# The two attention layers' factors are made inside their attention stages

### What is the reference?

```python
def _L0_gnn_ref(x, adj, W_seq, a1, a2, W_out, b_out):
    seq = (x @ W_seq).reshape(N, H, DH)
    score1 = jnp.einsum('nhd,d->hn', seq, a1)
    score2 = jnp.einsum('nhd,d->hn', seq, a2)
    scores = score1[:, :, None] + score2[:, None, :]
    scores = jax.nn.leaky_relu(scores, negative_slope=ALPHA)
    scores = scores + (1.0 - adj)[None, :, :] * MASK_VAL
    attn = jax.nn.softmax(scores, axis=-1)
    hidden = jnp.einsum('hij,jhd->ihd', attn, seq).reshape(N, D_IN)
    ...
```

### What was edited?

`heads_factors` is gone. Both attention stages make `fac` at their head. The largest value over the partitions comes from TensorE (turn `top`, reduce on VectorE, put it on a diagonal, multiply by ones) in place of GpSimd's all-reduce. In `heads_attend`, TensorE turns the score rows in four pieces, ScalarE copies them and SyncE stores them, behind the first `seq` loads; `keep` waits for the first group's `seq` loads. In `norm_project`, four more products per tile give the rows directly, and they are stored at that stage's end; `heads_attend_halves` loads its first `arow` before `seq`.

```diff
-def heads_factors(pr, c, scores, fac, arow_dram, H):
-    ...
 def heads_attend(pr, c, scores, fac, seq_dram, arow_dram, hid_dram, H, DH, keep):
     ...
         def _(pool):
+            for b in range(4):
+                pool.wait_ge(seq_loaded[b], 16 * (NT // 4))
             keep(pool)
     ...
             for j in range(4):
                 load_seq(0, j)
+            sp.wait_ge(rows_done, 4)
+            sp.dma_start(arow_dram[0:H, :], rows).then_inc(arow_stored, 16)
+            load_next(0, range(4, 8))
+            sp.wait_ge(arow_stored, 16)
             load_arow(0)
             load_arow(1)
-            load_next(0, range(4, NT))
+            load_next(0, range(8, NT))
             load_next(1, range(4))
     ...
+            def weights():
+                act.wait_ge(work_done, 1)
+                nc.scalar.activation(fac[:, 0], work[0], ACT.Exp)
+                nc.scalar.activation(fac[:, 1], work[0], ACT.Exp, scale=0.2).then_inc(fac_done, 1)
+            def ends():
+                act.wait_ge(work_done, 2)
+                nc.scalar.activation(fac[:, 2], work[2], ACT.Exp, scale=0.8)
+                nc.scalar.activation(fac[:, 3], work[1], ACT.Exp, scale=-0.8).then_inc(fac_done, 1)
+                act.wait_ge(shift_done, 1)
+            def copy_rows(k):
+                act.wait_ge(rows_turned, k + 1)
+                nc.scalar.copy(rows[:, 4 * P * k:4 * P * (k + 1)], turned_rows[k]).then_inc(rows_done, 1)
             act.sem_inc(sums_read, BANKS)
+            weights()
+            for k in range(4):
+                copy_rows(k)
+            ends()
     ...
+            def factors():
+                a, b = scores[:, 0], scores[:, 1]
+                largest = wide[:].unsqueeze(1).broadcast_to([P, NT, H])
+                nc.vector.tensor_reduce(top[:], b.rearrange("p t h -> p h t"), AX.X, ALU.max).then_inc(top_done, 1)
+                nc.vector.tensor_scalar(fac[:, 4], b, -1.0, None, ALU.mult)
+                nc.vector.tensor_scalar(fac[:, 5], b, STEEP, None, ALU.mult).then_inc(shift_done, 1)
+                dve.wait_ge(top_turned, 1)
+                nc.vector.tensor_reduce(most[:], turned_top[:], AX.X, ALU.max).then_inc(order_top, 1)
+                dve.wait_ge(order_top, 1)
+                nc.vector.tensor_scalar(corner[:], c["id32"][0:H, 0:H], most[:, 0:1], None, ALU.mult).then_inc(corner_done, 1)
+                dve.wait_ge(wide_done, 1)
+                nc.vector.tensor_tensor(work[0], b, largest, ALU.subtract).then_inc(work_done, 1)
+                nc.vector.tensor_tensor(work[1], a, largest, ALU.add).then_inc(order_top, 1)
+                ...
             dve.sem_inc(all_read, BANKS_ALL)
+            factors()
+            dve.wait_ge(fac_done, 1)
     ...
+            def turn_top():
+                pe.wait_ge(top_done, 1)
+                nc.tensor.transpose(turned_top, top[:], c["id32"][:]).then_inc(top_turned, 1)
+            def widen_top():
+                pe.wait_ge(corner_done, 1)
+                nc.tensor.matmul(wide, c["ones32"][0:H, :], corner[:], start=True, stop=True).then_inc(wide_done, 1)
+            def turn_rows(k):
+                for v in range(4):
+                    ins = nc.tensor.transpose(turned_rows[k][:, cols(v, P)], scores[:, 0, 4 * k + v, :], c["id32"][:])
+                ins.then_inc(rows_turned, 1)
+            turn_top()
+            turn_rows(0)
+            widen_top()
+            for k in range(1, 4):
+                turn_rows(k)
 def heads_attend_halves(pr, c, scores, fac, seq_dram, arow_dram, hid_dram, H, DH):
     ...
+            load_arow(0)
             for j in range(4):
                 load_seq(0, j)
-            load_arow(0)
             load_arow(1)
     ...
+            weights()
+            ends()
             act.wait_ge(a_loaded[0], 16)
     ...
+            factors()
             dve.sem_inc(sums_read, TH)
+            dve.wait_ge(fac_done, 1)
     ...
+            turn_top()
+            widen_top()
             for r in range(ROUNDS):
                 round_of(r)
 def norm_project(..., seq_dram, arow_dram, scores, H, DH):
     ...
+            for half in range(2):
+                sp.wait_ge(seq_done, NT // 2 * (half + 1))
+                sp.dma_start(arow_dram[0:H, cols(half, N // 2)], arows[:, cols(half, N // 2)]).then_inc(arow_stored, 16)
             sp.wait_ge(adj_loaded, 16 * 4)
+            sp.wait_ge(arow_stored, 32)
     ...
                 for k in range(KC):
-                    ins = nc.tensor.matmul(sc[t % 2][:, 0:2 * H], hT[t % 2][:, k, :], wa[:, k, :], start=(k == 0), stop=(k == KC - 1))
+                    nc.tensor.matmul(sc[t % 2][:, 0:2 * H], hT[t % 2][:, k, :], wa[:, k, :], start=(k == 0), stop=(k == KC - 1))
+                for k in range(KC):
+                    ins = nc.tensor.matmul(sc[t % 2][0:H, P:2 * P], wa[:, k, 0:H], hT[t % 2][:, k, :], start=(k == 0), stop=(k == KC - 1))
                 ins.then_inc(proj_done, 1)
     ...
                 nc.scalar.copy(scores[:, :, t, :], sc[t % 2][:, 0:2 * H].rearrange("p (v h) -> p v h", v=2))
+                nc.scalar.copy(arows[:, cols(t, P)], sc[t % 2][0:H, P:2 * P])
                 nc.scalar.copy(seq[t % 2][:], proj[t % 2][:]).then_inc(seq_done, 1)
```

More of the change, by code:

```diff
@@ L148, in _ @@
             nc.gpsimd.memset(c["ones16"][:], 1.0)
+            nc.gpsimd.memset(c["ones32"][:], 1.0)
             nc.gpsimd.memset(c["zero16"][:], 0.0)
@@ L487, in heads_attend @@
-def heads_attend(pr, c, fac, seq_dram, arow_dram, hid_dram, H, DH, keep):
+def heads_attend(pr, c, scores, fac, seq_dram, arow_dram, hid_dram, H, DH, keep):
     nc = pr.nc
@@ L510, in heads_attend @@
         y = [pr.sb(f"y{u}", [P, NT, DH]) for u in range(2)]
-        acc = [pr.ps(f"acc{k}", [P, PER, 2, W]) for k in range(BANKS)]
-        acc_all = [pr.ps(f"acc_all{k}", [P, PER_ALL, PARTS, W]) for k in range(BANKS_ALL)]
+        top_done, shift_done, top_turned, corner_done, wide_done, work_done, fac_done, order_top = (pr.sem(n) for n in (
+            "top_done", "shift_done", "top_turned", "corner_done", "wide_done", "work_done", "fac_done", "order_top"))
+        top, most, corner = pr.sb("top", [P, H]), pr.sb("most", [H, 1]), pr.sb("corner", [H, H])
+        work = (S[0][:, :, 0, 0:H], S[0][:, :, 1, 0:H], S[1][:, :, 0, 0:H])
+        rows = arow[1][0:H, :]
+        room = [pr.ps(f"room{k}", [P, 4 * P]) for k in range(BANKS + 1)]
+        acc = [room[k][:, 0:PER * 2 * W].rearrange("p (t v w) -> p t v w", v=2, w=W) for k in range(BANKS)]
+        turned_rows = [r[0:H, :] for r in room]
+        room_all = [pr.ps(f"room_all{k}", [P, 4 * P]) for k in range(BANKS_ALL)]
+        acc_all = [r[:, 0:PER_ALL * PARTS * W].rearrange("p (t q w) -> p t q w", q=PARTS, w=W) for r in room_all]
+        turned_top, wide = room_all[0][0:H, 0:P], room_all[1][:, 0:H]
+        rows_turned, rows_done, arow_stored = pr.sem("rows_turned"), pr.sem("rows_done"), pr.sem("arow_stored")
         seq_loaded, rest_done, cast_done = ([pr.sem(f"{n}{b}") for b in range(4)] for n in ("seq_loaded", "rest_done", "cast_done"))
@@ L665, in mix @@
                 nc.vector.tensor_tensor(y[u][:], q[:, :, 0:DH], den[:].broadcast_to([P, NT, DH]), ALU.mult).then_inc(y_done, 1)
+            def factors():
[11 more added lines that the diff above has]
+                nc.vector.tensor_tensor(work[1], a, largest, ALU.add).then_inc(order_top, 1)
+                dve.wait_ge(order_top, 2)
+                nc.vector.tensor_scalar(work[2], work[1], 0.0, None, ALU.min).then_inc(order_top, 1)
+                dve.wait_ge(order_top, 3)
+                nc.vector.tensor_scalar(work[1], work[1], 0.0, None, ALU.max).then_inc(work_done, 1)
             dve.sem_inc(all_read, BANKS_ALL)
+            factors()
+            dve.wait_ge(fac_done, 1)
             for four in range(NT // 4):
@@ L675, in _ @@
                     if j == 8 and h:
+                        if h == 1:
+                            dve.wait_ge(fac_done, 2)
                         mix(h - 1)
@@ L725, in _, with heads_attend_halves @@
                 masked(h)
-def heads_attend_halves(pr, c, fac, seq_dram, arow_dram, hid_dram, H, DH):
+def heads_attend_halves(pr, c, scores, fac, seq_dram, arow_dram, hid_dram, H, DH):
     nc = pr.nc
@@ L759, in heads_attend_halves @@
         y = [pr.sb(f"y{u}", [P, TH, DH]) for u in range(2)]
-        acc = [pr.ps(f"acc{k}", [P, 2, PARTS, W]) for k in range(TH)]
+        top_done, shift_done, top_turned, corner_done, wide_done, work_done, fac_done, order_top = (pr.sem(n) for n in (
+            "top_done", "shift_done", "top_turned", "corner_done", "wide_done", "work_done", "fac_done", "order_top"))
+        top, most, corner = pr.sb("top", [P, H]), pr.sb("most", [H, 1]), pr.sb("corner", [H, H])
+        work = [pr.sb(f"work{v}", [P, NT, H])[:] for v in range(3)]
+        room = [pr.ps(f"room{k}", [P, 512]) for k in range(TH)]
+        acc = [r[:, 0:2 * PARTS * W].rearrange("p (v q w) -> p v q w", v=2, q=PARTS) for r in room]
```

(18 more changed lines are left out.)

### Where does the old version spend its time?

One profiled execution on the slowest core, in us unless ns is written; L12 is line 12 of the kernel. 1 busy time (PEld: TensorE's weight loads), 2 busy tenths in 40 slices (PEclk: granted clock), 3 DMA queues, 4 the chain that ended last, 5 costly groups with the idle time before them and its releaser, 6 DMA issues. The chain is left out here.

```text
span 3647.9 us, 71898 instructions
## 1 busy us (share of the span) xinstructions
PE 3186.0 (87%) x30416; PEld 2246.5 (62%) x30416; DVE 2445.7 (67%) x3776; ACT 1450.1 (40%) x2072; POOL 434.7 (12%) x570
## 2 busy tenths in 40 slices
PE   7599999979877999978689986658989899899999
PEld 5499999944355444447455743348888767544444
DVE  6499999744478887129999993759999733233332
ACT  4477777635443333132232211246776433111111
POOL 1200000011144000116111220310000000000000
PEclk9799999999988999989899998779999999999999
DMA  7531111043252000024323210821111131111110
GB/s 256 165 142 53 41 55 48 24 138 121 88 188 95 24 18 18 23 81 135 136 78 107 98 58 15 314 78 31 42 35 34 40 137 52 73 61 60 60 60 32
DMA packets 173568, 302.33 MB, mean 83 GB/s; under 512 B 66889, under 2 KB 100553, under 8 KB 165961
## 3 DMA queue, kind: packets, MB, share of 16 engines
q1 hardware_dynamic: 146512, 210.08, 17.5%
q0 software_dynamic: 26768, 88.10, 6.2%
HBM read 200.42 MB, written 96.67 MB: 81 GB/s over the span
## 5 line engine op out<-in xcount | busy, mean ns | idle before, releaser
L1564 PE MATMUL o<-Xa,WT 128*128 128x512 f32 x1024 | 446.0, 593 | 0.0
L941 PE MATMUL acc<-R,above 128*128 128x195 bf16 x2048 | 405.1, 252 | 31.2 <-DVE under L890 31.2
L579 ACT ACTIVATE M<-arow,fac 128x2048 bf16<-128x2048 f32 x192 | 371.9, 1994 | 136.2 <-PE acc L713 135.8
L713 PE MATMUL acc<-R,M 128*128 128x66 bf16 x12288 | 388.3, 193 | 6.9 <-issue 6.9
L713 PEld LDWEIGHTS acc<-R,M 128*128 128x128 bf16 x12288 | 386.4, 97 | 7.5 <-issue 7.5
L1721 DVE SCALAR_TENSOR_TENSOR below<-E,th 128x2048 bf16<-128x2048 f32 x160 | 386.3, 2470 | 1.4
L1588 PE MATMUL zps<-XW,edges 128*128 128x256 bf16 x3072 | 344.7, 276 | 47.9 <-issue 18.8
L1588 PEld LDWEIGHTS zps<-XW,edges 128*128 128x128 bf16 x3072 | 302.5, 99 | 93.2 <-issue 49.2
L1564 PEld LDWEIGHTS o<-Xa,WT 128*128 128x128 f32 x1024 | 193.5, 191 | 240.2 <-issue 240.2
L832 ACT ACTIVATE above<-arow,fac 128x1024 bf16<-128x1024 f32 x256 | 276.0, 1138 | 102.2 <-PE acc L941 92.5
L941 PE MATMUL acc<-R,under 128*128 128x195 bf16 x1536 | 278.6, 254 | 0.0
(11 more groups left out here) (347 smaller groups left out, 5207.8 us busy)
## 6 DMA issues: line engine op xcount, KB each, us to landing
edges<-tiles_dram SPq DMA_DIRECT2D x64, 512.0 KB, 3.9
arow<-arow_dram SPq DMA_DIRECT2D x24, 1024.0 KB, 5.0
raw<-in_adj SPq DMA_DIRECT2D x16, 1024.0 KB, 5.1
a<-in_adj SPq DMA_DIRECT2D x16, 1024.0 KB, 7.0
XW<-parts SPq DMA_DIRECT2D x16, 768.0 KB, 8.1
x<-in_x SPq DMA_DIRECT2D x32, 256.0 KB, 5.1
seq_dram<-seq POOLq DMA_DIRECT2D x32, 256.0 KB, 3.5
seq<-seq_dram SPq DMA_DIRECT2D x128, 64.0 KB, 3.9
```

The lines of the kernel that those rows point to most:

```text
L579: nc.scalar.activation(M[(NT * h + j) % NM][:], arow[h % 2][:], ACT.Relu, bias=fac[:, 5, j, h:h + 1], scale=STEEP) \
L713: ins = nc.tensor.matmul(acc[k][:, t % PER].rearrange("p v w -> p (v w)"), M[(NT * h + j) % NM][:, cols(t, P)], R[:, slot, j, p].rearrange ...
L941: ins = nc.tensor.matmul(acc[k][:, side].rearrange("p q w -> p (q w)"), mask, rows.rearrange("p q w -> p (q w)"), start=(j == 0 and n == 0 ...
L1564: ins = nc.tensor.matmul(o[:], WT[u % 2][:, j, :], Xa[:, j, :], start=(j == 0), stop=(j == NT - 1))
```

### How long did it take before?

| what | us |
|---|---|
| profiled execution, its own time | 3649.7 |
| its span | 3647.9 |
| TensorE busy in the span | 3186.0 (87%) |
| VectorE's first instruction of `heads_factors`, layer 0 | 125.96 |
| SyncE's first `seq` load of `heads_attend` | 142.16 |
| ScalarE's last copy of `norm_project` | 2404.76 |
| VectorE's first instruction of `heads_factors`, layer 2 | 2411.07 |
| SyncE's first `seq` load of `heads_attend_halves` | 2426.47 |

### What was predicted before the run?

The prediction took a chain of single steps, not an engine, as the limit where the change acts; 3645.9 less 23 us in layer 0 and net 12 in layer 2 gave about 3611 us, between 3601 and 3622.

### What happened to the run time?

The changed kernel takes 3614.22 us (median of three runs, 3613.13 to 3615.34) against 3645.88 us before: 31.7 us less. The estimated ratio is 0.99 with a 95% interval of 0.9884 to 0.9916; the two medians give 0.9913. The profiled execution took 3614.22 us with a span of 3612.3 us. The two spans differ by 35.6 us, more than the medians do, because the profiled execution of before (3649.7 us) lay 3.8 us over its median.

A forecast was written before the change was run, and what follows sets the result against it.

The forecast's parts named there:

- the sum: Whole kernel: 3645.9 - 23 (layer 0) - 12 (layer 2, net) = about 3611 us.
- the forecast's 35 us: Whole kernel: the gains forecast, 23 us in layer 0 and net 12 us in layer 2.
- layer 0's chain: Layer 0, up to the first masked product: it starts near 157 us instead of 180.31, a gain of 23 us.
- layer 2's projection: Layer 2: four more products per tile, some 0.85 us for each of 16 tiles less 8 gaps; ends about 5 us later.
- The first `R`: Layer 0's attention stage: first R by 137 us, eleven earlier than 147.90.
- the rest: Layer 0, after the first R at 137 us: last casts near 152, first masked product near 157.
- The stores move under the first heads, whose loads have slack.: Layer 0's first heads: the held-back adjacency stores run there, where loads have slack; no cost was given.
- The named way to end slower: Delayed 16 MB stores collide with next group's seq loads, stalling VectorE's queue: four heads at 10 us each, about 3655 us.
- Layer 2's attention stage: Layer 2: ScalarE's first mask starts about 4.5 us into a stage beginning at 2411 us, 17 us earlier.

### Why the prediction held, and what it had wrong

The forecast was 3611 us (3601 to 3622), the time is 3614.22. The main cause of the gain is the one that the forecast named: in layer 0 no engine but a chain of single steps set the time between the projection and the first masked product, and the change shortens that chain from 54.4 to 27.2 us. Kernels with parts of the change show what each part is worth there, from the factors' start to the first masked product. With only the maximum taken by TensorE the chain lasts 46.6 us. With the whole change but the adjacency stores let go at once it lasts 42.9 (161.99 - 119.09), and with the stores held back 27.2. So the largest part, 15.7 us, comes from holding the stores off the seq loads; the maximum gives 7.8, and making the factors inside the stage 3.7, taken in this order.

In whole kernels, the new maximum alone took 3629.95 us, a ratio to before of 0.9945 (20 us less). Of that 7.0 us lie at the program's start, ahead of the chain, and some 13 in the two factor stages. Letting the stores go at once made the changed kernel 12 us slower, by ratios to before.

But the sum came near partly by luck. In the traces the forecast's 35 us stand against 35.6. The forecast left out 9.1 us gained ahead of layer 0's factors and 8.1 lost in head 1, and it had layer 0's chain 4.1 too small and the cost in layer 2's projection 4.9 too small. Point by point:

- **Layer 0's chain, forecast 23 us less: 27.1 measured** (36.2 of lead at the first masked product less 9.1 at the factors' start). The first `R` was forecast 11 us after the stage start and came after 8.4; the rest was forecast at 20 us and took 18.9.
- **Nothing was forecast ahead of the factors: 7.0 us were gained at the very start.** The sum took the start of layer 0's factors, 125.96 us, as given. Before, GpSimd stands idle for 7.20 us ahead of the masks of its constants, and the work of the other engines starts behind them. A like wait shows at the two all-reduces, for which VectorE waits 7.70 and 8.21 us. An unused all-reduce put back late in the program brings a gap of 7.08 us back at the start; put back early, with elementwise work of GpSimd behind it, it doesn't. The reading that fits is that a switch between GpSimd's code for the all-reduce and that for its other work costs some 7 us, and that a launch pays it at its start when the one before ended on the all-reduce. The traces show the gap and what brings it back, but not the switch itself. The Trainium skill, GPSIMD Engine Reference, section 2.1 (Instruction dispatch), gives about 6 us for loading the code at the first call of a freshly loaded kernel, with no instruction of its own in the profile. The gap here has no instruction of its own either, but is longer, 7.1 to 7.2 us at the start. A further 2.1 us of the lead at the factors is scatter: in the profiles that have the early table load the factors start at 116.8 to 119.1 us.
- **The step that failed: "The stores move under the first heads, whose loads have slack."** The loads did have slack; TensorE hadn't. Head 1 took 43.7 us instead of 35.7, while the 8 MB store landed: TensorE was idle for 5.9 us of "issue" in four gaps, and 2.1 us went to slower blocks (128 products in 5.58 us against 4.16). For 3.4 us of that head the granted clock was at its lower level, 1.2 of 2.4 GHz, which began at the end of the gap of 2.03 us. The named way to end slower looked for a stall of VectorE on seq loads, and it was TensorE that stalled. (Its 3655 us doesn't come out of its terms either: four heads at 10 us on top of 3611 are 3651.) With the stores let go at once, or held until four heads were done, head 1 takes 35.7 us, and in the second case heads 4 and 5 take 44.4 and 47.5. So the collision is shown. How it works is not. That the fetch of TensorE's instructions starves is one reading: the blocks between the gaps have 128 or 256 products, each with a weight load of its own. Against it, the instruction queue brings its 0.11 MB in 7 packets within some 35 us of a quiet and of a disturbed head alike, and the last of the four gaps (211.0 to 212.8 us) comes 8 us after the store had landed, under the next loads. By the Trainium skill, Runtime: NRT & Kernel Launch, section Instruction fetch mechanics, an engine's instructions come in 16 KiB blocks of 256 over a DMA queue of its own, and the cost at a block's end is mostly hidden. An estimate from that figure makes 128 products with their weight loads one such block; no run here shows the fetch itself.
- **Layer 2's attention stage, forecast 17 us less: 17.0 measured** (33.7 - 16.7). The first mask comes 4.9 us after the factors' start, forecast 4.5.
- **Layer 2's projection, forecast 5 us more: 9.9 measured** (26.6 - 16.7). The forecast took 16 groups of four extra products at 0.85 us and let them fill 8 gaps of 1.06. From the first turned tile to the last score product TensorE's busy time grew by 14.9 us (80.4 to 95.3), 0.93 a tile. Its idle time fell by only 5.5 (10.0 to 4.5): six gaps had that size, not eight, and they shrank to 0.16, while the two longer ones at the start (2.14 and 3.52) stayed. The last 0.5 us lie behind the last product. Taking the extra products out again, and making the rows at the head of the attention stage, gave 10.5 us back in the projection and cost 7.5 in the attention stage. So this part of the change doesn't pay, by about 3 us in the trace; the medians don't tell it apart from nothing.
- **Sum in the traces:** 7.0 + 2.1 at the start, 27.1 in layer 0 up to the first masked product, 1.1 in head 0, less 8.1 in head 1, less 2.6 between the layers, less 9.9 in the projection, 17.0 in layer 2's attention, 1.9 behind it: 35.6, as the spans say. The cause of the 2.6 and the 1.9 is open; they are within what two executions of one kernel differ by (3644.82 to 3649.05).

### What carries over to other kernels?

Before a serial stretch at a stage's head is re-tiled, take out of it what waits for an engine with a slow entry: a small GpSimd reduction over partitions cost 8.7 us up to its first use, where turn, reduce, diagonal and a product with ones took 2.4, and with it went another 7 us at the program's start. Bulk stores that wait for nothing belong behind the loads that a serial stretch waits for: holding 16 MB of them back shortened the stretch by 15.7 us. They then want to be put beside work that TensorE doesn't bound: the same 16 MB cost about 8 us under heads 0 and 1 and 20.5 under heads 4 and 5. An extra product is free only up to the gap that it really fills; with a gap of 1.06 us in every second tile, two groups of 1.04 stretched each pair of tiles by 1.1 (10.7 to 11.8).

### What did the runs show of the hardware?

- With the last all-reduce of GpSimd late in the program, the program starts with a gap of 7.08 to 7.20 us on GpSimd; with none, or with one that elementwise work of GpSimd follows, the gap is at most 0.30. That this is a switch of code carried over from one launch to the next is inferred.
- A 128x16 maximum over partitions, spread to all of them, took 2.4 us by a turn, a reduction, a diagonal and a product with ones, against 8.7 us by GpSimd's all-reduce.
- Under stores of 8 MB, TensorE stands still for 0.9 to 3.1 us at a time while it waits for nothing that the profile shows; heads of 35.7 us take 43.7 to 47.5. The granted clock was 0.96 in the disturbed heads, against 1.00 in the quiet ones. In head 1 of the changed kernel it fell to its lower level at the end of the 2.03 us gap and rose 3.4 us later (0.78 in 194.1 to 201.7 us), so the fall follows the gap.
